# Matrix logarithm on one core: g and v handed to TensorE in two halves

## The chip, the cores and the metric

The kernel runs on one core of a Trainium2 chip. The metric is the device time of one execution, in microseconds (us), on that core. Engines are named PE (TensorE: matmuls, with PEld for its weight loads), DVE (VectorE), ACT (ScalarE), POOL (GpSimd) and SP (SyncE, which here only issues transfers). PSUM is the memory into which matmuls write; SBUF is the working memory.

## The reference

The input is x of shape 512 x 16 x 64 x 64: for each of 512 images, 16 matrices of 64 x 64. Four layers are added to x one after the other, each of a group-normalised x. Only the first matters here; it takes the logarithm of each matrix, mixes the 16 logarithms of an image, and takes the exponential:

```python
x = x + _L0_conv_ref(_gn(x), L0_conv_weights)
# _L0_conv_ref:
logs = _sym_matfunc(x, lambda w: jnp.log(jnp.maximum(w, EPS)))   # v f(w) v^T
mixed = jnp.einsum('ic,bcmn->bimn', w_sm, logs)
return _sym_matfunc(mixed, jnp.exp)
```

The three layers after it are convolutions over x.

## The kernel before, in words

Five stages run one after another: group statistics, logarithm (`spectral_log`), mixing, exponential, convolutions. The change is in the logarithm alone.

The logarithm is computed without eigenvalues, by 16 steps of products of symmetric matrices. The images are taken in 128 groups of four. A group is two lots (l = 0, 1); a lot is two images, and a tile of a lot is 128 partitions x 1024 float32: two images (b, 512 columns each) of 8 columns of matrices (j, 64 columns each), two matrices stacked on the partitions. A product of a lot is 64 matmuls of 64 x 64, two matrices stacked times two images times eight j.

One step k does, for each lot, in this chain:

1. PE: y = X X, into the PSUM tile `ps[l]`.
2. DVE, L543: G = h I + y, from PSUM to SBUF. It releases PE (semaphore `g_ready`) and POOL.
3. PE: G G, into `pg[l]`.
4. DVE, L547: V = d I + G G (`v_ready`).
5. PE: X V, into `ps[l]`.
6. ACT, L515: the next X is X V, scaled (`x_ready`), and the next step begins.

Beside the chain DVE adds G G to a running sum S (L553, after both V), and POOL adds or subtracts G to the other running sum (L392). In each step PE, DVE and ACT do lot 0 and then lot 1 of each number above, in that order, in queues written by hand.

Every fourth step (`SYM = 4`, so 4 of the 16) is longer: the product X V is held by ACT in `XV` (L513), PE also makes V X into `pg[l]`, for which it waits until DVE has added `pg[l]` to S (`v_summed`), and DVE writes the next X as the mean of the two (L560). On PE the steps are an inner loop of four within an outer loop of four; the extra product stands at the end of the outer loop's body. DVE and ACT have the 16 steps written out.

At the end of a group DVE joins the two sums (L567, L568), PE makes the next group's transposes and this group's last product (L98), DVE begins the next X (L534) and writes the result (L578).

The matmuls of a product are issued by `crossed_product` behind a `pe.nop`, which carries the wait. Its loop over j is outermost, so that the first 32 matmuls read and write columns of j = 0 to 3 of both images.

Of the kernel before, what the change touches and what calls it, by code (L numbers as in the profile page):

```python
# [7 lines left out]
ALU = mybir.AluOpType  # L8
# [7 lines left out]
CG = C // 2  # L16
LOT = 2
W = LOT * CG * N
LOTS = 2
BANK = 512  # L20
# [63 lines left out]
    return t.rearrange("b (g c) h w -> b (c h) g w", c=2)  # L84


def lot_product(pe, psum, lhsT, rhs):

    pe.nop(nofuse=True)
    for window in range(LOT):
        for j in range(CG):
            for half in range(2):
                b = (window + half) % LOT
                rows = slice(half * HALF, half * HALF + HALF)
                cols = slice(b * BANK + j * N, b * BANK + j * N + N)
                last = pe.matmul(psum[rows, cols], lhsT[rows, cols], rhs[rows, cols], start=True, stop=True)  # L98
    return last


def crossed_product(pe, psum, lhsT, rhs):

    pe.nop(nofuse=True)
    for j in range(CG):
        for b in range(LOT):
            for half in range(2):  # L110
                rows = slice(half * HALF, half * HALF + HALF)
                to = half ^ b
                there = slice(to * HALF, to * HALF + HALF)
                cols = slice(b * BANK + j * N, b * BANK + j * N + N)
                last = pe.matmul(psum[there, cols], lhsT[rows, cols], rhs[rows, cols], start=True, stop=True)  # L115
    return last
# [176 lines left out]
def spectral_log(nc, x, stats, logs):  # L293

    B = x.shape[0]
    GROUPS = B // (LOT * LOTS)
    STEPS = len(Plan.LOG_STEPS)  # L300
    LOG_EPS = math.log(LOG_FLOOR)
    SYM = 4
# [3 lines left out]
    with ExitStack() as ctx:  # L306
# [9 lines left out]
        ident = sb("log_ident", [P, W])  # L316
# [5 lines left out]
        X = sb("log_X", [P, LOTS, W])  # L322
        G = sb("log_G", [P, LOTS, W])
        V = sb("log_V", [P, LOTS, W])
# [5 lines left out]
        ps = [ctx.enter_context(nc.psum_tensor(f"log_ps{i}", [P, W], F32)) for i in range(LOTS)]  # L330
# [7 lines left out]
        product_ready = sems("log_product")  # L338
        g_ready = sems("log_g_ready")
# [10 lines left out]
        block = ctx.enter_context(nc.Block())  # L350

        CONSTS = 2
        XS = STEPS + 1


# [20 lines left out]
        @block.gpsimd  # L376
        def _(pool):
            build_identity(pool, ident, const_step, ident_ready)
            pool.wait_ge(ident_ready, 1)
            pool.tensor_scalar(half_constant[:, :], ident[:, :], 0.5 * constant, None, ALU.mult).then_inc(consts, 1)  # L380
            pool.tensor_scalar(floor[:, :], ident[:, :], LOG_EPS, None, ALU.mult).then_inc(consts, 1)  # L381
            for l in range(LOTS):
                pool.memset(credit[:, l:l + 1], 0.0).then_inc(stored[l], 1)
            pool.wait_ge(consts, CONSTS)

            def step(g, k):
                to = S[(k + 1) % 2]
                for l in range(LOTS):
                    pool.wait_ge(g_ready[l], g * STEPS + k + 1)
                    if k > 0:  # L390
                        pool.wait_ge(v_summed[l], g * STEPS + k)
                    pool.tensor_tensor(to[:, l, :], half_constant[:, :] if k == 0 else to[:, l, :], G[:, l, :],  # L392
                                       ALU.add if rows[k][3] else ALU.subtract).then_inc(g_summed[l], 1)

            def end(g):
                for l in range(LOTS):
                    pool.wait_ge(l_ready[l], g + 1)
                    pool.tensor_tensor(S[0][:, l, :], V[:, l, :], floor[:, :], ALU.add).then_inc(lf_ready[l], 1)

            with pool.Fori(0, GROUPS) as g:  # L400
                for k in range(STEPS):
                    step(g, k)
                end(g)
# [49 lines left out]
        @block.tensor  # L453
        def _(pe):
            pe.wait_ge(ident_ready, 1)

            def transpose(g, l):
                pe.wait_ge(xs_ready[l], g + 1)
                lot_product(pe, ps[l], xs[:, l], ident).then_inc(product_ready[l], 1)

            def steps(g):
                with pe.Fori(0, STEPS // SYM) as q:
                    with pe.Fori(0, SYM) as j:
                        for l in range(LOTS):
                            pe.wait_ge(x_ready[l], g * XS + q * SYM + j + 1)
                            crossed_product(pe, ps[l], X[:, l], X[:, l]).then_inc(product_ready[l], 1)
                        for l in range(LOTS):
                            pe.wait_ge(g_ready[l], g * STEPS + q * SYM + j + 1)
                            crossed_product(pe, pg[l], G[:, l], G[:, l]).then_inc(product_ready[l], 1)
                        for l in range(LOTS):  # L470
                            pe.wait_ge(v_ready[l], g * STEPS + q * SYM + j + 1)
                            crossed_product(pe, ps[l], X[:, l], V[:, l]).then_inc(product_ready[l], 1)
                    for l in range(LOTS):
                        pe.wait_ge(v_summed[l], g * STEPS + q * SYM + SYM)
                        crossed_product(pe, pg[l], V[:, l], X[:, l]).then_inc(product_ready[l], 1)

            def end(g, more):
                if more:
                    for l in range(LOTS):
                        pe.wait_ge(x_ready[l], g * XS + XS)  # L480
                        transpose(g + 1, l)
                for l in range(LOTS):
                    pe.wait_ge(x_ready[l], g * XS + XS)
                    pe.wait_ge(l_ready[l], g + 1)
                    lot_product(pe, pg[l], X[:, l], V[:, l]).then_inc(product_ready[l], 1)

            for l in range(LOTS):
                transpose(0, l)
            with pe.Fori(0, GROUPS - 1) as g:
                steps(g)  # L490
                end(g, True)
            steps(GROUPS - 1)
            end(GROUPS - 1, False)

# [34 lines left out]
        def _(dve):  # L529
# [7 lines left out]
            def step(g, k):  # L537
                h, d, _, _, weight = rows[k]
                for l in range(LOTS):
                    dve.wait_ge(product_ready[l], count_y(g, k))  # L540
                    if k > 0:
                        dve.wait_ge(g_summed[l], g * STEPS + k)
                    nc.vector.scalar_tensor_tensor(G[:, l, :], ident[:, :], h, ps[l][:, :],  # L543
                                                   ALU.mult, ALU.add).then_inc(g_ready[l], 1)
                for l in range(LOTS):
                    dve.wait_ge(product_ready[l], count_gg(g, k))
                    nc.vector.scalar_tensor_tensor(V[:, l, :], ident[:, :], d, pg[l][:, :],  # L547
                                                   ALU.mult, ALU.add).then_inc(v_ready[l], 1)
                to = S[k % 2]
                for l in range(LOTS):  # L550
                    if k > 0:
# [973 lines left out]
```

## Time and profile before

| | us |
|---|---|
| median of 3 runs | 27791.17 (27782.34 to 27796.05) |
| the profiled execution, its own time | 27786.92 |
| its span, first to last instruction | 27785.0 |

Busy time over that span: PE 23793.0 us (86%), DVE 21803.4 us (78%), POOL 12096.8 us (44%), ACT 8297.3 us (30%). The logarithm runs from about 350 us to about 18985 us, two thirds of the span. A share of the whole span mixes five stages, so the rows below are read inside the logarithm.

### The profile page before, as it was taken

What the parts mean: (1) busy time and instruction counts of PE and PEld (TensorE: products, weight loads), DVE (VectorE), ACT (ScalarE), POOL (GpSimd) and SP (SyncE); (2) the same over time, 40 slices, a digit from 0 to 9 for tenths busy, and PEclk for the clock granted to TensorE, in tenths of its full rate; (3) what the DMA queues carried; (4) which work ended last, traced back from release to release, by engine and by line L of the source; (5) the groups of instructions that cost most, each with busy time, mean ns of one, the idle gap of its engine ahead of it and who ended that gap; (6) DMA issues with size and microseconds to landing.
All of it is one profiled execution on the core that took longest, in us unless ns stands there. A gap on an engine that the chain in (4) does not pass through costs nothing. (4 is left out here: it accounts for less than half of the span.)

```text
span 27785.0 us, 2162331 instructions
## 1 busy us (share of the span) xinstructions
PE 23793.0 (86%) x1020938; PEld 19134.4 (69%) x1020938; DVE 21803.4 (78%) x24054; ACT 8297.3 (30%) x12290; POOL 12096.8 (44%) x7491
## 2 busy tenths in 40 slices
PE   4888888888888888888888888887799989999998
PEld 3888888888888888888888888884588833333333
DVE  8888888888888888888888888884466655555555
ACT  1222223222222223222222223221233333333333
POOL 2555555555555555555555555551255510000000
PEclk9999999999999999999999999998999999999999
DMA  5000000000000000000000000005888722211221
GB/s 204 18 17 19 19 19 15 19 19 19 18 17 19 19 19 15 19 19 19 17 17 19 19 19 15 19 19 231 246 163 163 163 52 50 48 48 48 49 50 46
DMA packets 3411801, 1414.71 MB, mean 51 GB/s; under 512 B 3288544, under 2 KB 3288864, under 8 KB 3387168
## 3 DMA queue, kind: packets, MB, share of 16 engines
q1 hardware_dynamic: 3411744, 1413.99, 20.2%
q8 instruction: 32, 0.52, 0.0%
q14 instruction: 25, 0.20, 0.0%
HBM read 809.67 MB, written 536.90 MB: 48 GB/s over the span
## 5 line engine op out<-in xcount | busy, mean ns | idle before, releaser
L392 POOL TENSOR_TENSOR log_S<-log_S,log_G 128x1024 f32<-128x1024 f32 x3840 | 9039.8, 2376 | 6985.8 <-DVE log_G L543 6985.8
L515 ACT ACTIVATE log_X<-log_ps 128x1024 f32<-128x1024 f32 x3072 | 3147.8, 1025 | 10472.2 <-PE log_ps L115 10314.8
L115 PE MATMUL log_pg<-log_G 64*64 64x64 f32 x262144 | 4766.8, 223 | 1252.6 <-DVE log_G L543 1251.8
L543 DVE SCALAR_TENSOR_TENSOR log_G<-log_ident,log_ps 128x1024 f32<-128x1024 f32 x4096 | 4817.0, 1217 | 1046.7 <-PE log_ps L115 1046.7
L115 PEld LDWEIGHTS log_pg<-log_G 64*64 64x64 f32 x262144 | 4385.3, 137 | 1630.2 <-issue 1474.0
L547 DVE SCALAR_TENSOR_TENSOR log_V<-log_ident,log_pg 128x1024 f32<-128x1024 f32 x4096 | 4827.5, 1219 | 543.4 <-PE log_pg L115 543.4
L115 PE MATMUL log_ps<-log_V,log_X 64*64 64x64 f32 x262144 | 4736.8, 222 | 589.3 <-DVE log_V L547 586.7
L115 PEld LDWEIGHTS log_ps<-log_V,log_X 64*64 64x64 f32 x262144 | 4359.3, 136 | 960.4 <-issue 805.9
L115 PE MATMUL log_ps<-log_X 64*64 64x64 f32 x262144 | 4463.4, 221 | 612.9 <-ACT log_X L515 370.4
L115 PEld LDWEIGHTS log_ps<-log_X 64*64 64x64 f32 x262144 | 4199.1, 134 | 877.2 <-issue 831.6
L553 DVE SCALAR_TENSOR_TENSOR log_S<-log_pg,log_S 128x1024 f32<-128x1024 f32 x3840 | 4510.0, 1216 | 0.0
L1194 PE MATMUL net_ps<-net_PAD,net_main 128*128 128x512 f32 x6144 | 3016.5, 634 | 292.1 <-POOL net_PAD L1097 292.1
L1194 PEld LDWEIGHTS net_ps<-net_PAD,net_main 128*128 128x128 f32 x6144 | 1137.5, 196 | 1912.4 <-issue 1566.0
L1091 POOL COPY net_PAD<-net_PAD 128x16 f32<-128x16 f32 x512 | 109.8, 215 | 4903.7 <-ACT net_PAD L1240 4903.6
L513 ACT ACTIVATE log_XV<-log_ps 128x1024 f32<-128x1024 f32 x1024 | 1049.2, 1025 | 2611.4 <-PE log_ps L115 2557.0
L504 ACT ACTIVATE log_xs<-log_xin,log_stat 128x64 f32<-128x64 f32 x4096 | 1553.8, 429 | 13.4 <-POOL log_floor L381 13.4
L1202 PE MATMUL net_ps<-net_PAD,net_circ 32*32 32x512 f32 x12288 | 1454.0, 602 | 0.0
L560 DVE SCALAR_TENSOR_TENSOR log_X<-log_pg,log_XV 128x1024 f32<-128x1024 f32 x1024 | 1206.3, 1220 | 221.9 <-PE log_pg L115 221.9
L892 ACT ACTIVATE exp_E<-exp_ps 128x512 f32<-128x512 f32 x1536 | 834.2, 601 | 1651.3 <-PE exp_ps L151 1651.0
L1366 DVE TENSOR_TENSOR net_X<-net_ps,net_X 128x1024 f32<-128x1024 f32 x256 | 313.6, 1225 | 1232.6 <-PE net_ps L1194 1232.6
L151 PE MATMUL exp_ps<-exp_E 64*64 64x64 f32 x65536 | 1161.2, 221 | 68.4 <-issue 54.1
L151 PEld LDWEIGHTS exp_ps<-exp_E 64*64 64x64 f32 x65536 | 1101.5, 134 | 115.7 <-issue 110.0
(158 smaller groups left out, 20168.2 us busy)
## 6 DMA issues: line engine op xcount, KB each, us to landing
stat_X<-in_x SPq DMA_DIRECT2D x64, 2048.0 KB, 10.7
log_xin<-in_x SPq DMA_DIRECT2D x512, 256.0 KB, 3.2
logs<-log_F SPq DMA_DIRECT2D x512, 256.0 KB, 3.4
mix_src<-logs SPq DMA_DIRECT2D x64, 2048.0 KB, 12.9
mixed<-mix_dst SPq DMA_DIRECT2D x64, 2048.0 KB, 7.3
exp_M<-mixed SPq DMA_DIRECT2D x512, 256.0 KB, 4.5
exp_XR<-in_x SPq DMA_DIRECT2D x512, 256.0 KB, 4.1
x<-exp_OUT SPq DMA_DIRECT2D x512, 256.0 KB, 4.1
```

The source lines that it names most:

```text
L115: last = pe.matmul(psum[there, cols], lhsT[rows, cols], rhs[rows, cols], start=True, stop=True)
L151: last = pe.matmul(psum[there, out], lhsT[rows, cols], rhs[rows, cols], start=True, stop=True)
L392: pool.tensor_tensor(to[:, l, :], half_constant[:, :] if k == 0 else to[:, l, :], G[:, l, :], ALU.add if rows[k][3] else ALU.subtract).the ...
L504: ins = nc.scalar.activation(xs[:, l, cols], xin[:, l, cols], ACT.Identity, bias=stat[:, l, b, CG + j:CG + j + 1], scale=stat[:, l, b, j:j ...
L513: nc.scalar.mul(XV[:, l, :], ps[l][:, :], 0.5 * rows[k][2]).then_inc(xv_held[l], 1)
L515: nc.scalar.mul(X[:, l, :], ps[l][:, :], rows[k][2]).then_inc(x_ready[l], 1)
L543: nc.vector.scalar_tensor_tensor(G[:, l, :], ident[:, :], h, ps[l][:, :], ALU.mult, ALU.add).then_inc(g_ready[l], 1)
L547: nc.vector.scalar_tensor_tensor(V[:, l, :], ident[:, :], d, pg[l][:, :], ALU.mult, ALU.add).then_inc(v_ready[l], 1)
L553: nc.vector.scalar_tensor_tensor(to[:, l, :], pg[l][:, :], weight, half_constant[:, :] if k == 0 else to[:, l, :], ALU.mult, ALU.add).then ...
L560: nc.vector.scalar_tensor_tensor(X[:, l, :], pg[l][:, :], 0.5 * rows[k][2], XV[:, l, :], ALU.mult, ALU.add).then_inc(x_ready[l], 1)
L1194: last = pe.matmul(outs[r], main[r][:, j - 1, dx, :], pads[r][:, 1:1 + BLOCKS, dx:dx + N], start=(dx == 0), stop=(dx == TAPS - 1))
L1202: pe.matmul(outs[r][there], circ[rows, j - 1, dx, there], pads[r][rows, first:first + BLOCKS, dx:dx + N], start=False, stop=False)
```

## The change

DVE writes G and V of a lot in two instructions each instead of one: first the columns of j = 0 to 3 of both images, then those of j = 4 to 7. Each raises its semaphore by one, so that the counts of `g_ready` and `v_ready` double. PE issues each `crossed_product` in two parts of 32 matmuls, each behind its own `nop`. In G G and in X V the first part waits for the first half of G or V, and the second part for the second half. In X X and V X the second part has no wait of its own. POOL waits for both halves of G and does its addition in one instruction as before. Step, sums, order of lots and buffers stay as they are.

```diff
+def halves_of(t, part):
+    return t.rearrange("p (b n) -> p b n", b=LOT)[:, :, part * BANK // 2:(part + 1) * BANK // 2]
...
-def crossed_product(pe, psum, lhsT, rhs):
+def crossed_product(pe, psum, lhsT, rhs, part):
     pe.nop(nofuse=True)
-    for j in range(CG):
+    for j in range(part * CG // 2, (part + 1) * CG // 2):
...
+        PARTS = 2
...
-                    pool.wait_ge(g_ready[l], g * STEPS + k + 1)
+                    pool.wait_ge(g_ready[l], PARTS * (g * STEPS + k + 1))
...
                             pe.wait_ge(x_ready[l], g * XS + q * SYM + j + 1)
-                            crossed_product(pe, ps[l], X[:, l], X[:, l]).then_inc(product_ready[l], 1)
+                            crossed_product(pe, ps[l], X[:, l], X[:, l], 0)
+                            crossed_product(pe, ps[l], X[:, l], X[:, l], 1).then_inc(product_ready[l], 1)
                         for l in range(LOTS):
-                            pe.wait_ge(g_ready[l], g * STEPS + q * SYM + j + 1)
-                            crossed_product(pe, pg[l], G[:, l], G[:, l]).then_inc(product_ready[l], 1)
+                            pe.wait_ge(g_ready[l], PARTS * (g * STEPS + q * SYM + j) + 1)
+                            crossed_product(pe, pg[l], G[:, l], G[:, l], 0)
+                            pe.wait_ge(g_ready[l], PARTS * (g * STEPS + q * SYM + j) + 2)
+                            crossed_product(pe, pg[l], G[:, l], G[:, l], 1).then_inc(product_ready[l], 1)
                         for l in range(LOTS):
-                            pe.wait_ge(v_ready[l], g * STEPS + q * SYM + j + 1)
-                            crossed_product(pe, ps[l], X[:, l], V[:, l]).then_inc(product_ready[l], 1)
+                            pe.wait_ge(v_ready[l], PARTS * (g * STEPS + q * SYM + j) + 1)
+                            crossed_product(pe, ps[l], X[:, l], V[:, l], 0)
+                            pe.wait_ge(v_ready[l], PARTS * (g * STEPS + q * SYM + j) + 2)
+                            crossed_product(pe, ps[l], X[:, l], V[:, l], 1).then_inc(product_ready[l], 1)
                     for l in range(LOTS):
                         pe.wait_ge(v_summed[l], g * STEPS + q * SYM + SYM)
-                        crossed_product(pe, pg[l], V[:, l], X[:, l]).then_inc(product_ready[l], 1)
+                        crossed_product(pe, pg[l], V[:, l], X[:, l], 0)
+                        crossed_product(pe, pg[l], V[:, l], X[:, l], 1).then_inc(product_ready[l], 1)
...
-                    nc.vector.scalar_tensor_tensor(G[:, l, :], ident[:, :], h, ps[l][:, :],
-                                                   ALU.mult, ALU.add).then_inc(g_ready[l], 1)
+                    for part in range(PARTS):
+                        nc.vector.scalar_tensor_tensor(halves_of(G[:, l, :], part), halves_of(ident[:, :], part), h,
+                                                       halves_of(ps[l][:, :], part),
+                                                       ALU.mult, ALU.add).then_inc(g_ready[l], 1)
...
-                    nc.vector.scalar_tensor_tensor(V[:, l, :], ident[:, :], d, pg[l][:, :],
-                                                   ALU.mult, ALU.add).then_inc(v_ready[l], 1)
+                    for part in range(PARTS):
+                        nc.vector.scalar_tensor_tensor(halves_of(V[:, l, :], part), halves_of(ident[:, :], part), d,
+                                                       halves_of(pg[l][:, :], part),
+                                                       ALU.mult, ALU.add).then_inc(v_ready[l], 1)
```

## Rows read from the trace of the kernel before

**Rows 1.** The page's first part: busy us, share of span, instructions.

```profile
PE 23793.0 (86%) x1020938; PEld 19134.4 (69%) x1020938; DVE 21803.4 (78%) x24054; ACT 8297.3 (30%) x12290; POOL 12096.8 (44%) x7491
```

**Rows 2.** Busy time by window, inside the logarithm: length, engines, granted clock, DMA.

```profile
10000.00:15000.00 5000.00, 4309.16 (x237716) 4018.40 (x237710) 4475.37 (x3851) 1490.05 (x2204) 2762.81 (x1169) 0.99 0.08 18
```

**Rows 3.** The page's costliest groups: busy us, mean ns; idle before, releaser.

```profile
L392 POOL TENSOR_TENSOR log_S<-log_S,log_G 128x1024 f32<-128x1024 f32 x3840 | 9039.8, 2376 | 6985.8 <-DVE log_G L543 6985.8
L515 ACT ACTIVATE log_X<-log_ps 128x1024 f32<-128x1024 f32 x3072 | 3147.8, 1025 | 10472.2 <-PE log_ps L115 10314.8
L115 PE MATMUL log_pg<-log_G 64*64 64x64 f32 x262144 | 4766.8, 223 | 1252.6 <-DVE log_G L543 1251.8
L543 DVE SCALAR_TENSOR_TENSOR log_G<-log_ident,log_ps 128x1024 f32<-128x1024 f32 x4096 | 4817.0, 1217 | 1046.7 <-PE log_ps L115 1046.7
...
L547 DVE SCALAR_TENSOR_TENSOR log_V<-log_ident,log_pg 128x1024 f32<-128x1024 f32 x4096 | 4827.5, 1219 | 543.4 <-PE log_pg L115 543.4
L115 PE MATMUL log_ps<-log_V,log_X 64*64 64x64 f32 x262144 | 4736.8, 222 | 589.3 <-DVE log_V L547 586.7
...
L553 DVE SCALAR_TENSOR_TENSOR log_S<-log_pg,log_S 128x1024 f32<-128x1024 f32 x3840 | 4510.0, 1216 | 0.0
...
L560 DVE SCALAR_TENSOR_TENSOR log_X<-log_pg,log_XV 128x1024 f32<-128x1024 f32 x1024 | 1206.3, 1220 | 221.9 <-PE log_pg L115 221.9
```

**Rows 4.** Timeline of a plain step: start, length, engine, instructions merged, idle before.

```profile
10012.65 2.35 DVE L543 SCALAR_TENSOR_TENSOR log_G<-log_ident,log_ps 128x1024 f32<-128x1024 f32 x2 [0.59 <-PE log_ps L115]
10013.95 4.70 POOL L392 TENSOR_TENSOR log_S<-log_S,log_G 128x1024 f32<-128x1024 f32 x2 [3.10 <-DVE log_G L543]
...
10014.01 2.29 PE L115 MATMUL log_pg<-log_G 64*64 64x64 f32 x128 [0.53 <-DVE log_G L543]
10015.23 2.35 DVE L547 SCALAR_TENSOR_TENSOR log_V<-log_ident,log_pg 128x1024 f32<-128x1024 f32 x2 [0.24 <-PE log_pg L115]
...
10016.60 2.29 PE L115 MATMUL log_ps<-log_V,log_X 64*64 64x64 f32 x128 [0.30 <-DVE log_V L547]
10017.50 2.35 DVE L553 SCALAR_TENSOR_TENSOR log_S<-log_pg,log_S 128x1024 f32<-128x1024 f32 x2
10017.82 2.15 ACT L515 ACTIVATE log_X<-log_ps 128x1024 f32<-128x1024 f32 x2 [4.99 <-PE log_ps L115]
10019.10 2.04 PEld L115 LDWEIGHTS log_ps<-log_X 64*64 64x64 f32 x128 [0.35 <-issue]
10019.14 2.14 PE L115 MATMUL log_ps<-log_X 64*64 64x64 f32 x128 [0.24 <-ACT log_X L515]
...
10020.44 2.35 DVE L543 SCALAR_TENSOR_TENSOR log_G<-log_ident,log_ps 128x1024 f32<-128x1024 f32 x2 [0.59 <-PE log_ps L115]
```

**Rows 5.** Timeline of the fourth step after it, up to the next step's G.

```profile
10028.24 2.35 DVE L543 SCALAR_TENSOR_TENSOR log_G<-log_ident,log_ps 128x1024 f32<-128x1024 f32 x2 [0.60 <-PE log_ps L115]
...
10032.20 2.29 PE L115 MATMUL log_ps<-log_V,log_X 64*64 64x64 f32 x128 [0.30 <-DVE log_V L547]
10033.10 2.35 DVE L553 SCALAR_TENSOR_TENSOR log_S<-log_pg,log_S 128x1024 f32<-128x1024 f32 x2
...
10034.56 2.20 PE L115 MATMUL log_pg<-log_X,log_V 64*64 64x64 f32 x128
...
10035.86 2.36 DVE L560 SCALAR_TENSOR_TENSOR log_X<-log_pg,log_XV 128x1024 f32<-128x1024 f32 x2 [0.42 <-PE log_pg L115]
...
10037.23 2.29 PE L115 MATMUL log_ps<-log_X 64*64 64x64 f32 x128 [0.48 <-DVE log_X L560]
10038.54 2.35 DVE L543 SCALAR_TENSOR_TENSOR log_G<-log_ident,log_ps 128x1024 f32<-128x1024 f32 x2 [0.32 <-PE log_ps L115]
```

**Rows 6.** Timeline cut to single pieces: one product of 64, lot 1's G.

```profile
10008.80 1.16 PE L115 MATMUL log_ps<-log_V,log_X 64*64 64x64 f32 x64 [0.30 <-DVE log_V L547]
...
10013.78 1.21 DVE L543 SCALAR_TENSOR_TENSOR log_G<-log_ident,log_ps 128x1024 f32<-128x1024 f32 x1
```

**Rows 7.** Timeline of DVE in the exponential, 128x512 from PSUM.

```profile
20002.96 0.68 DVE L904 SCALAR_TENSOR_TENSOR exp_R<-exp_ps,exp_R 128x512 f32<-128x512 f32 x1
20003.56 2.48 DVE L908 SCALAR_TENSOR_TENSOR exp_C<-exp_ps,exp_c 128x512 f32<-128x512 f32 x4
20005.95 2.48 DVE L913 SCALAR_TENSOR_TENSOR exp_E<-exp_ps,exp_R 128x512 f32<-128x512 f32 x4
```

**Rows 8.** PE's weight loads in the exponential: a loop's last product, its next first.

```profile
20008.54 0.59 PEld L151 LDWEIGHTS exp_ps<-exp_E 64*64 64x64 f32 x32
...
20009.35 0.38 PEld L151 LDWEIGHTS exp_ps<-exp_E 64*64 64x64 f32 x14 [0.22 <-issue]
```

**Rows 9.** First steps of two groups: timeline, then windows (PE clock third from last).

```profile
10117.28 3.32 PE L115 MATMUL log_pg<-log_G 64*64 64x64 f32 x128 [2.23 <-DVE log_G L543]
...
14191.27 2.29 PE L115 MATMUL log_pg<-log_G 64*64 64x64 f32 x128 [2.23 <-DVE log_G L543]
...
10117.00:10121.00 4.00, 3.72 (x153) 3.75 (x157) 2.85 (x4) 0.00 (x0) 3.78 (x2) 0.60 0.93 208
14191.00:14195.00 4.00, 3.44 (x195) 3.21 (x195) 3.77 (x5) 0.00 (x0) 3.80 (x2) 1.00 0.93 207
```

## The prediction, made before the run

> **What bounds the kernel now.** I began with the page's busy shares. PE is busy for 86% of the span and DVE for 78% [rows 1], but these mix five stages. A window inside the logarithm shows 4309 us of PE and 4475 us of DVE in 5000 [rows 2]: DVE 90%, PE 86%, neither full. So I looked for idle time in the costliest groups. DVE waits 1046.7 us before G and 543.4 us before V, each time for PE; PE waits 1252.6 us before G G and 589.3 us before X V, each time for DVE [rows 3]. Two nearly full engines that wait for each other point to a chain. G counts 4096 instructions of one lot, so there are 2048 steps; L560 counts 1024, so 512 of them are long [rows 3].
>
> The timeline shows the chain. A plain step lasts 7.79 us from G to G (10012.65 to 10020.44), and the G after that comes 7.80 us later (10028.24) [rows 4, 5]. For lot 0: G starts at 0 (10012.65) and takes 1.22 us, G G starts at 1.36, V at 2.58, X V at 3.95, ACT's X at 5.17, X X at 6.49, the next G at 7.79 [rows 4]. Each begins about 0.15 us after the end of the one before it; only X X comes later, for a reason below. In the same step DVE has six instructions with starts about 1.13 us apart (lot 1's G starts at 10013.78 [rows 6]), so 6.8 us of work in 7.8. What ends last is lot 0's chain, and DVE has 0.59 us idle before G and 0.24 before V [rows 4].
>
> **The change, part by part.** All times now count from lot 0's first G.
>
> *The halves on DVE.* No row of the logarithm has a 128x512 instruction of this form, but the exponential has: 0.68 us each from PSUM, four of them in 2.48 us, and the next four 2.39 us after the first [rows 7]. So starts of halves lie 2.39 / 4 = 0.60 us apart. These four are what G or V of two lots becomes. Below, starts could not lie closer than 0.53 us: that is what 512 elements cost (1.13 for 1024 less 0.60 for 512). Above, if none began before the last had ended, 0.68. I take 0.60, the row with the same shape, operands and release. Eight halves take 4.78 us in place of 4 x 1.13 = 4.52 us: +0.26 us of DVE per step.
>
> The Trainium skill (VectorE: DVE Perf Modes, "The TRN2 errata") says that each instruction pays a fixed latency, that many small tiles pay it each time, and gives 120 cycles plus the elements for PSUM to SBUF at 0.96 GHz: 0.66 us for a half, as an estimate. The trace agrees that a split costs, but with 0.60 against 1.13 us it is 0.07 us a piece.
>
> *What they hand over.* G G begins after the first half: 0.68 + 0.14 = 0.82 instead of 1.36 (the 0.14 is from G's end at 10013.87 to 10014.01 [rows 4]). One product of 64 matmuls takes 1.16 us, of which the last one's depth is 0.22 [rows 3, 6]; 32 take 0.47 + 0.22. The second half of G ends at 0.60 + 0.68 = 1.28, its matmuls run from 1.42 to 2.11. V could start at 2.17, but DVE is with lot 1's G until 4 x 0.60 = 2.39. So V starts at 2.39, gains 0.19 and not the whole 0.54: the stall before V goes, and DVE itself is late next. V's halves start at 2.39, 2.99, 3.59 and 4.18; the sums S at 4.78 and 5.91; DVE is free at 7.04.
>
> *From V to the next G.* Lot 0's X V ends at 2.99 + 0.68 + 0.14 + 0.69 = 4.50, and ACT's X (1.03 us [rows 3], begun 0.06 later) would be ready at 5.6. But PE has lot 1's X V first: its last half follows V's half at 4.18, begins at 4.18 + 0.68 + 0.14 = 5.00 and ends at 5.69. X X of lot 0 then starts after PE's own loop end. Before, X X came 0.25 us after the end of lot 1's X V (18.89 to 19.14) and 0.30 after lot 0's X on ACT (18.84), twice the usual 0.15, so PE's loop and not ACT set it; its weight loads were idle 0.35 us [rows 4]. In the exponential, where the loop's last product has 32 matmuls, that idle is 0.22 [rows 8]: 0.13 less. So the gap is between 0.12 and 0.25; I take 0.17, nearer to the row with 32. X X starts at 5.86.
>
> *Two parts of one product without a wait.* X X of both lots takes 2.14 us with a `nop` in its middle, where 2 x 0.94 + 0.22 = 2.10 would do: a seam costs 0.04 us [rows 4]; in V X it costs 0.10 (2.20 us) [rows 5]. I take 0.04. X X of lot 0 takes 1.20 us, to 7.06. G follows a product by 0.15 (10011.34 + 1.16 = 12.50 to 12.65, the same form at 10019.14 and 10020.44). The next G is at 7.21 instead of 7.80: **0.59 us per plain step**.
>
> *The register work for the doubled counts* on PE and POOL costs nothing where PE waits for a half anyway: G G has 0.1 us between first part's end (1.29) and second half's arrival (1.42). *POOL* waits for both halves, 1.28 instead of 1.22, and then adds for 4.70 us [rows 4]; it is done at 6.1 and G of the next step needs it at 7.21.
>
> *The long step.* S of lot 0 starts at 8 x 0.60 = 4.78 instead of 4.86 (10033.10) and V X waits for its end: 4.78 + 1.22 + 0.14 = 6.14. Before, V X started at 6.32 behind PE's own X V [rows 5]. With one seam it ends at 7.34, X on DVE starts 0.14 later at 7.48 and ends at 8.70; lot 1's V X follows S at 7.13, runs from 7.27 to 8.47. X X started 0.15 us after X's end and 0.47 us after lot 1's V X [rows 5]; the one gives 8.85, the other 8.94, and I take 8.90. With X X 1.20 and 0.15, G is at 10.25 instead of 10.30: 0.05 us, between 0.10 gained and, with seams of 0.10, 0.05 lost. The cover that stalls gave is gone here: the sum S, which PE now waits for, stood behind PE before.
>
> *The sum.* Plain steps, 2048 - 512 = 1536 (a group's first step has the same chain): 1536 x 0.59 = 906 us. Long steps: 512 x 0.05 = 26 us. Together 932. The profiled execution took 27787 us, 4 us below the median of the runs, which is nothing: **26855 us**, 3.4% less. With the gap at 0.12 and 0.10 saved per long step the gain is 1034 (26753); with 0.25, seams of 0.10 and 0.05 lost, 1536 x 0.45 - 26 = 665 (27122). A floor: all of DVE's idle time before G and V, 1590 us, less the added 0.26 x 2048 = 532, is 1058 us (26729).
>
> At a group's first step PE has been idle 2.23 us before G G; in one such step the granted clock then fell to half (0.60 mean over 4 us, G G 3.32 us), in another it did not (2.29 us) [rows 9]. The half brings G G 0.54 us sooner after that gap. If the clock fell less often, up to 1 us per group, 128 us, would come on top; I count nothing.
>
> **The rivals.**
>
> *The sequencer takes part of it.* Each wait on a doubled count has register work before it. If that stands bare by 0.12 us before X V's last half, with the gap of 0.25 and seams of 0.10, a plain step gains 0.33 and a long one loses 0.10: 507 - 51 = 456 us, 27331. For it: PE's loop end already costs 0.25. Against: the exponential runs 32-matmul products behind waits with 0.22 between loads.
>
> *The halves do not overlap on DVE (slower).* If a half starts only when the one before has ended, 0.68 apart, the chain grows by 7 x 0.08 = 0.56, so a plain step gains only 0.03, while each long step has S 8 x 0.08 = 0.64 later and loses 0.59: 302 - 46 = 256 us more, 28043. Gain and loss meet where 1536 x 7d + 512 x 8d = 932, d = 0.063, so at 0.66 us between starts. Against it: 2.39 us for four [rows 7], and whole ones overlap too. For it: there the SBUF side of a half is one run of columns, here it is two.
>
> *It does what it says and nothing comes of it.* At that same 0.66 us plain steps gain 0.15 and long ones lose 0.45: 27787. This is what the 120 cycles plus elements of the Trainium skill (VectorE: DVE Perf Modes, "The TRN2 errata") would give if no instruction hid them; by 0.60 us [rows 7] the trace does not agree.
>
> *More.* The clock stays up in the first steps, or the loop gap vanishes: 26600 to 26740.
>
> **How the numbers follow.** Forecast (26740 to 27130) 0.62; sequencer (27130 to 27340) 0.18; no change 0.06; slower 0.09; more 0.05. The likeliest case gives 26855. The range from 26720 to 27330 leaves out the slower, the unchanged and most of "more", under 2 in 10. Forecast, sequencer and more are faster by over 0.2%, which is about what a measurement can tell from no change: 0.85; same 0.06; slower 0.09.
>
> **What would show it.** Halves at 0.68 us, starts 0.60 apart, and about 7.2 us from G to G; DVE's idle before V gone and before G from 0.59 to about 0.1 us; PE waiting some 0.1 us between the parts of G G; long steps at 10.2 to 10.3. Wrong would be starts of 0.66 or more, a gap before X X that grew, idle time between parts of X X above 0.1, or a lower granted clock within the steps.

## The result and the profile after

The changed kernel takes 26675.43 us (median of 4 runs, 26667.21 to 26682.39), the kernel before beside it 27791.68 us (median of 4): a ratio of 0.9599, with a 95% interval of 0.9582 to 0.9615. That is 1116 us gained, where 932 were forecast; 26675 lies 45 us below the range. The profiled execution's span went from 27785.0 to 26665.3 us.

The page's first part and one window inside the logarithm, of the changed kernel (beside [rows 1, 2]):

```profile
PE 24317.1 (91%) x1020938; PEld 20145.6 (76%) x1020938; DVE 22127.5 (83%) x32246; ACT 8295.1 (31%) x12290; POOL 12081.3 (45%) x7491
```

```profile
10000.00:15000.00 5000.00, 4732.51 (x252841) 4564.54 (x252837) 4857.80 (x6440) 1581.95 (x2340) 2939.34 (x1245) 1.00 0.09 20
```

DVE is now busy for 97% of the window (it was 90%), PE for 95% (86%), and the mean granted clock in it is 1.00 (0.99). DVE's work grew by 22127.5 - 21803.4 = 324 us over the span.

The costliest groups, beside [rows 3] (G is L558, V L564, S L571, the long step's X L578):

```profile
L400 POOL TENSOR_TENSOR log_S<-log_S,log_G 128x1024 f32<-128x1024 f32 x3840 | 9027.9, 2372 | 5892.6 <-DVE log_G L558 5892.6
...
L121 PE MATMUL log_pg<-log_G 64*64 64x64 f32 x262144 | 5092.8, 223 | 216.7 <-DVE log_G L558 215.1
L558 DVE SCALAR_TENSOR_TENSOR log_G<-log_ident,log_ps 128x512 f32<-128x512 f32 x8192 | 5077.3, 682 | 191.3 <-PE log_ps L121 141.3
L121 PE MATMUL log_ps<-log_V,log_X 64*64 64x64 f32 x262144 | 5093.7, 223 | 3.7 <-issue 3.7
L564 DVE SCALAR_TENSOR_TENSOR log_V<-log_ident,log_pg 128x512 f32<-128x512 f32 x8192 | 5061.4, 678 | 1.4 <-PE log_pg L121 1.4
...
L571 DVE SCALAR_TENSOR_TENSOR log_S<-log_pg,log_S 128x1024 f32<-128x1024 f32 x3840 | 4501.6, 1212 | 0.0
...
L121 PE MATMUL log_pg<-log_X,log_V 64*64 64x64 f32 x65536 | 1173.9, 221 | 225.0 <-DVE log_S L571 225.0
...
L578 DVE SCALAR_TENSOR_TENSOR log_X<-log_pg,log_XV 128x1024 f32<-128x1024 f32 x1024 | 1206.2, 1219 | 166.4 <-PE log_pg L121 166.4
```

Read the last columns against [rows 3]. DVE waited 1046.7 us before G and now waits 191.3; before V 543.4, now 1.4. PE waited 1252.6 us before G G and now waits 216.7; before X V 589.3, now 3.7. In the plain steps the waits that the change aimed at are gone, on both engines: what is left before G G is nearly all in the groups' first steps, 1.69 us in each. One wait came, as the prediction said: in the long steps PE now waits for the sum S before V X, 225.0 us in all.

The timeline of a plain step and of the long step behind it (start, length, engine; idle time is shown in brackets, and very short idle times are merged away), beside [rows 4, 5]:

```profile
10012.51 2.48 DVE L558 SCALAR_TENSOR_TENSOR log_G<-log_ident,log_ps 128x512 f32<-128x512 f32 x4
...
10013.34 2.49 PE L121 MATMUL log_pg<-log_G 64*64 64x64 f32 x128
10013.87 4.70 POOL L400 TENSOR_TENSOR log_S<-log_S,log_G 128x1024 f32<-128x1024 f32 x2 [2.50 <-DVE log_G L558]
10014.91 2.47 DVE L564 SCALAR_TENSOR_TENSOR log_V<-log_ident,log_pg 128x512 f32<-128x512 f32 x4
...
10015.73 2.49 PE L121 MATMUL log_ps<-log_V,log_X 64*64 64x64 f32 x128
...
10017.30 2.35 DVE L571 SCALAR_TENSOR_TENSOR log_S<-log_pg,log_S 128x1024 f32<-128x1024 f32 x2
10018.27 1.02 ACT L529 ACTIVATE log_X<-log_ps 128x1024 f32<-128x1024 f32 x1 [0.17 <-PE log_ps L121]
...
10018.35 2.25 PE L121 MATMUL log_ps<-log_X 64*64 64x64 f32 x128
...
10019.66 2.48 DVE L558 SCALAR_TENSOR_TENSOR log_G<-log_ident,log_ps 128x512 f32<-128x512 f32 x4
...
10024.45 2.34 DVE L571 SCALAR_TENSOR_TENSOR log_S<-log_pg,log_S 128x1024 f32<-128x1024 f32 x2
...
10025.81 2.29 PE L121 MATMUL log_pg<-log_X,log_V 64*64 64x64 f32 x128 [0.44 <-DVE log_S L571]
...
10027.12 2.36 DVE L578 SCALAR_TENSOR_TENSOR log_X<-log_pg,log_XV 128x1024 f32<-128x1024 f32 x2 [0.32 <-PE log_pg L121]
...
10028.53 1.68 PE L121 MATMUL log_ps<-log_X 64*64 64x64 f32 x89 [0.42 <-DVE log_X L578]
10029.84 0.69 DVE L558 SCALAR_TENSOR_TENSOR log_G<-log_ident,log_ps 128x512 f32<-128x512 f32 x1 [0.36 <-PE log_ps L121]
```

The plain step takes 19.66 - 12.51 = 7.15 us, the long one 29.84 - 19.66 = 10.18. G's four halves take 2.48 us, as in the exponential [rows 7], and V begins 2.40 after G with no idle time before it.

### The profile page after: what moved, and what is told of

Same layout as the page of the kernel before. It is cut to its first block and busy times, and to the rows that moved or that the text cites. A ratio compares the mean times of both kernels' runs of the same rounds, so it can differ in the third digit from the quotient of the medians.

```text
span 26665.3 us, 2180763 instructions
## 1 busy us (share of the span) xinstructions
PE 24317.1 (91%) x1020938; PEld 20145.6 (76%) x1020938; DVE 22127.5 (83%) x32246; ACT 8295.1 (31%) x12290; POOL 12081.3 (45%) x7491
## 5 line engine op out<-in xcount | busy, mean ns | idle before, releaser
L121 PE MATMUL log_pg<-log_G 64*64 64x64 f32 x262144 | 5092.8, 223 | 216.7 <-DVE log_G L558 215.1
L558 DVE SCALAR_TENSOR_TENSOR log_G<-log_ident,log_ps 128x512 f32<-128x512 f32 x8192 | 5077.3, 682 | 191.3 <-PE log_ps L121 141.3
L121 PE MATMUL log_ps<-log_V,log_X 64*64 64x64 f32 x262144 | 5093.7, 223 | 3.7 <-issue 3.7
L564 DVE SCALAR_TENSOR_TENSOR log_V<-log_ident,log_pg 128x512 f32<-128x512 f32 x8192 | 5061.4, 678 | 1.4 <-PE log_pg L121 1.4
L121 PEld LDWEIGHTS log_pg<-log_G 64*64 64x64 f32 x262144 | 4805.5, 134 | 313.4 <-issue 230.6
L121 PE MATMUL log_ps<-log_X 64*64 64x64 f32 x262144 | 4604.9, 221 | 430.3 <-DVE log_X L578 162.2
L121 PEld LDWEIGHTS log_ps<-log_V,log_X 64*64 64x64 f32 x262144 | 4805.9, 134 | 92.4 <-issue 4.0
L121 PEld LDWEIGHTS log_ps<-log_X 64*64 64x64 f32 x262144 | 4311.3, 134 | 723.9 <-issue 651.4
L571 DVE SCALAR_TENSOR_TENSOR log_S<-log_pg,log_S 128x1024 f32<-128x1024 f32 x3840 | 4501.6, 1212 | 0.0
L527 ACT ACTIVATE log_XV<-log_ps 128x1024 f32<-128x1024 f32 x1024 | 1048.8, 1024 | 2282.7 <-PE log_ps L121 2282.7
L121 PE MATMUL log_pg<-log_X,log_V 64*64 64x64 f32 x65536 | 1173.9, 221 | 225.0 <-DVE log_S L571 225.0
L578 DVE SCALAR_TENSOR_TENSOR log_X<-log_pg,log_XV 128x1024 f32<-128x1024 f32 x1024 | 1206.2, 1219 | 166.4 <-PE log_pg L121 166.4
L121 PEld LDWEIGHTS log_pg<-log_X,log_V 64*64 64x64 f32 x65536 | 1078.6, 134 | 320.2 <-issue 280.3
```

The costliest lines, as they stand in the source:

```text
L527: nc.scalar.mul(XV[:, l, :], ps[l][:, :], 0.5 * rows[k][2]).then_inc(xv_held[l], 1)
L558: nc.vector.scalar_tensor_tensor(halves_of(G[:, l, :], part), halves_of(ident[:, :], part), h, halves_of(ps[l][:, :], part), ALU.mult, ALU ...
L564: nc.vector.scalar_tensor_tensor(halves_of(V[:, l, :], part), halves_of(ident[:, :], part), d, halves_of(pg[l][:, :], part), ALU.mult, ALU ...
L571: nc.vector.scalar_tensor_tensor(to[:, l, :], pg[l][:, :], weight, half_constant[:, :] if k == 0 else to[:, l, :], ALU.mult, ALU.add).then ...
L578: nc.vector.scalar_tensor_tensor(X[:, l, :], pg[l][:, :], 0.5 * rows[k][2], XV[:, l, :], ALU.mult, ALU.add).then_inc(x_ready[l], 1)
```

## The experiments

All were run beside the kernel before, and each kernel is the changed kernel with one edit. "Plain step", "long step" and "first steps" are from G to G over all groups, worked out from the starts of all G instructions in the trace of one execution: medians, and for a group's first step the mean, without the run's first group. The kernel before was timed again beside each set: 27794.8 us beside a, b, c and d, 27799.5 beside e, f, g and h, 27803.5 beside a2, b2, c2 and i. The ratios are to these.

| kernel | us | ratio to before, 95% | plain | long | first steps |
|---|---|---|---|---|---|
| before | 27791.7 | | 7.80 | 10.31 | 8.40 |
| changed | 26675.4 | 0.9599 [0.9582, 0.9615] | 7.16 | 10.17 | 7.22 |
| a_parts_only | 28001.1 | 1.0075 [1.0059, 1.0092] | 7.93 | 10.44 | 8.12 |
| a2_parts_only | 27807.3 | 1.0002 [0.9992, 1.0011] | 7.80 | 10.30 | 8.44 |
| b_g_halves | 27333.5 | 0.9835 [0.9818, 0.9851] | 7.60 | 10.11 | 7.66 |
| b2_g_halves | 27388.7 | 0.9850 [0.9834, 0.9867] | 7.60 | 10.10 | 7.65 |
| c_v_halves | 27272.1 | 0.9811 [0.9795, 0.9828] | 7.43 | 10.44 | 7.92 |
| c2_v_halves | 27173.5 | 0.9773 [0.9756, 0.9789] | 7.36 | 10.37 | 7.48 |
| d_no_early | 28178.3 | 1.0139 [1.0122, 1.0156] | 7.99 | 10.50 | 8.52 |
| e_first_step_only | 27902.3 | 1.0036 [1.0022, 1.0050] | 7.93 | 10.44 | 7.30 |
| f_all_but_first | 26820.5 | 0.9647 [0.9630, 0.9663] | 7.16 | 10.17 | 8.46 |
| g_quarters | 27590.9 | 0.9925 [0.9908, 0.9941] | 7.59 | 10.69 | 7.62 |
| h_short_sum | 26664.9 | 0.9591 [0.9575, 0.9607] | 7.16 | 10.14 | 7.21 |
| i_two_steps | 32950.0 | 1.1856 [1.1836, 1.1876] | 9.97 | 15.12 | 10.78 |

**Is it the early start?** In d the halves stay, and PE waits for the second one at once:

```diff
-    pe.wait_ge(g_ready[l], PARTS * (g * STEPS + q * SYM + j) + 1)
+    pe.wait_ge(g_ready[l], PARTS * (g * STEPS + q * SYM + j) + 2)
```

(and the same for `v_ready`).

> DVE writes G and V in halves, but PE waits for both halves before the first part. Theory: the split itself costs, 0.06 us per handover of lot 0 and more for lot 1, which DVE reaches later: plain step 7.86 to 7.98 us, long step 0.18 longer, 27950 to 28160 us. Rival (shorter instructions help by themselves, by releasing sooner or filling DVE better): under 27700 us.

It took 28178 us, 1.4% more than before and 18 above what was expected. Splitting by itself costs; the whole gain is the early start. From d to the changed kernel a plain step falls from 7.99 to 7.16. The timeline of d shows the old waits back in place:

```profile
9988.85 2.48 DVE L558 SCALAR_TENSOR_TENSOR log_G<-log_ident,log_ps 128x512 f32<-128x512 f32 x4 [0.59 <-PE log_ps L121]
...
9990.29 2.36 PE L121 MATMUL log_pg<-log_G 64*64 64x64 f32 x128 [0.59 <-DVE log_G L558]
9991.51 2.48 DVE L564 SCALAR_TENSOR_TENSOR log_V<-log_ident,log_pg 128x512 f32<-128x512 f32 x4 [0.17 <-PE log_pg L121]
...
9992.94 2.36 PE L121 MATMUL log_ps<-log_V,log_X 64*64 64x64 f32 x128 [0.29 <-DVE log_V L564]
```

**What do the two parts on PE cost?** In a, G and V are whole again and PE keeps two parts; so that PE's counts still hold, the whole one raises its semaphore by two:

```diff
-    for part in range(PARTS):
-        nc.vector.scalar_tensor_tensor(halves_of(G[:, l, :], part), ...).then_inc(g_ready[l], 1)
+    nc.vector.scalar_tensor_tensor(G[:, l, :], ident[:, :], h, ps[l][:, :], ...).then_inc(g_ready[l], PARTS)
```

(and the same for V). In a2 the whole one raises it by one, and both of PE's waits ask for the same count `g * STEPS + q * SYM + j + 1`.

> PE issues every product in two parts with the waits of the changed kernel, but DVE writes G and V whole and raises their semaphores by two at once. Theory (the gain is the early start, and a seam between two parts costs nothing): plain step 7.80 us and long step 10.3 as before, first steps of groups mostly above 8.6 us, 27790 us within 60. Rival (a seam or its register work costs 0.04 to 0.10 us, as the prediction took it): three seams in lot 0's chain, 0.1 to 0.3 us per step, 28000 to 28400 us.

> PE in two parts and DVE whole, as in the first run of this kind, but each whole G and V raises its semaphore by one as before the change, and both parts of a product wait for that same count. Theory (the 206 us of the first run came from raising a semaphore by two, for which DVE's wait becomes an instruction of its own and each G and V starts 0.065 us later; the seams are free): plain step 7.80 us, 27790 us within 60. Rival (the seams cost it): plain step 7.93 us as there, 28000 us.

a lost 0.75%, against its theory, and a2 nothing (1.0002). So the parts, the second `nop` and the second wait are free, and what a paid was the raise by two. The two also differ in that only a multiplies PE's counts by two, but the loss does not lie on PE: from G to G G both take 1.37 us, and V comes 2.66 us after G in a and 2.59 in a2. The groups by line show where (busy, mean ns, idle before); first a, then a2:

```profile
L561 DVE SCALAR_TENSOR_TENSOR log_V<-log_ident,log_pg 128x1024 f32<-128x1024 f32 x4096 | 4821.6, 1219 | 637.5 <-PE log_pg L121 637.5
L557 DVE SCALAR_TENSOR_TENSOR log_G<-log_ident,log_ps 128x1024 f32<-128x1024 f32 x4096 | 4817.5, 1218 | 1169.0 <-PE log_ps L121 1159.2 <-issue 9.8
```

```profile
L561 DVE SCALAR_TENSOR_TENSOR log_V<-log_ident,log_pg 128x1024 f32<-128x1024 f32 x4096 | 4827.5, 1219 | 547.8 <-PE log_pg L121 547.8
L557 DVE SCALAR_TENSOR_TENSOR log_G<-log_ident,log_ps 128x1024 f32<-128x1024 f32 x4096 | 4817.1, 1217 | 1055.2 <-PE log_ps L121 1055.2
```

DVE's idle time before G and V is 637.5 + 1169.0 = 1806.5 us in a and 1603.0 in a2: 203.5 us more, and the times differ by 194. In the trace an instruction that raises by two no longer carries its own wait; the wait is an instruction ahead of it (on average DVE ran 82 waits by themselves in a group of a, 26 in a2), and each G and V that follows a wait starts some 0.065 us later (7.93 - 7.80 over two such waits in the chain of a step). Over all steps that would be more than 203.5; a's first steps give some back (8.12 against 8.44), of which more below. An experiment with this edit therefore measures its own edit too: b, c, e and f hold it where they have a whole G or V.

**One of the two alone.** b has G in halves and V whole, c the reverse; b2 and c2 are the same two with the whole one raising by one, as in a2.

```diff
-    for part in range(PARTS):
-        nc.vector.scalar_tensor_tensor(halves_of(V[:, l, :], part), ...).then_inc(v_ready[l], 1)
+    nc.vector.scalar_tensor_tensor(V[:, l, :], ident[:, :], d, pg[l][:, :], ...).then_inc(v_ready[l], PARTS)
```

> Only G in halves, V whole with its semaphore raised by two. Theory (chain of lot 0, DVE starts 0.60 us apart for halves): V starts at 2.39 instead of 2.58, X X at 6.1 to 6.3 instead of 6.49, plain step 7.5 to 7.6 us, the long step about 0.15 shorter, and the clock no longer falls in a group's first step, as G G comes 0.54 us sooner there: 27200 to 27350 us. Rival (each handover gives half of the gain): 27230 us and first steps as before.

> Only V in halves, G whole with its semaphore raised by two. Theory: V starts at 2.58 as before, its last half at 4.38 instead of the whole one of lot 1 at 3.72, X V of lot 1 ends at 5.9 instead of 6.24, plain step 7.35 us, long step as before, the clock still falls in most first steps: 27050 to 27150 us. Gains of this and of the kernel with only G in halves add up to about the whole. Rival (each handover gives half of the gain): 27230 us.

> Only G in halves; V whole, raising its semaphore by one. Theory: 0.065 us per step less than the first run of this kind (27333 us), so plain step 7.53 us, 27200 us within 50. Rival (raising by two cost nothing): 27330 us.

> Only V in halves; G whole, raising its semaphore by one. Theory: plain step 7.36 us in place of 7.425, the clock falls in 50 to 80 of the first steps, 27140 to 27180 us; the gains of G alone and of V alone then add up to about 1230, some 10% more than the whole, as DVE is nearly full when both are in halves. Rival (raising by two cost nothing): 27270 us.

b came as expected. c, with 27272 us, missed its 27050 to 27150; its theory had left out the raise by two. c2 met its time by luck: the clock fell in 12 first steps and not in 50 to 80, which saved some tens of us, and the last stage took 76 us more, as shown below. The plain step of b2 equals that of b (7.60), with V 2.40 us after G in both: with G early, V's wait is not what sets the step, and the raise by two costs nothing there, against my theory. c2 is 0.06 us per step below c, where G's wait is on the chain. But b2's total is 55 us above b's, with equal steps; the intervals of the two overlap. Two queue rows, of b and then of b2, and a window over the last stage (after the exponential, 20480 matmuls in both) show that this is elsewhere:

```profile
q14 instruction: 26, 0.21, 0.0%
```

```profile
q14 instruction: 170, 1.39, 0.0%
```

```profile
21801.00:27321.00 5520.00, 4976.09 (x20480) 1789.26 (x20480) 3104.55 (x6495) 1801.64 (x2496) 514.98 (x2071) 0.95 0.20 49
```

```profile
21792.00:27384.00 5592.00, 4997.27 (x20480) 1793.63 (x20480) 3114.92 (x6495) 1801.81 (x2496) 517.56 (x2071) 0.95 0.20 48
```

In b2 the last stage, whose code nobody touched, takes 72 us longer, and 144 more packets of instructions were fetched; c2 shows the same 170 packets and 5598 us for that stage. By their times in the trace, 159 packets of that queue fall into this stage in b2, and 14 in b. In b2 DVE idles there for 56.7 us with nothing to wait for but the issue of its next instruction (57.5 in c2), and in b it never does. So waiting for instructions is most of the 72 us; why these two kernels fetch them anew and the others do not was not tried. With these 72 us taken out, G alone gains about 480 us (27803.5 - 27388.7 + 72 = 487 by b2, 461 by b) and V alone 27803.5 - 27173.5 + 76 = 706 (76 = 5598 less 5522 for that stage in the changed kernel): together some 1170 to 1190, where both at once give 1116. By the table the plain steps add up exactly (0.20 + 0.44 = 0.64) and the long ones nearly (0.21 - 0.06 against 0.14). What both remove is in the first steps: 0.75 + 0.92 = 1.67 us where both at once give 1.18, which over 128 groups is 63 us.

**Is the rest the clock in the groups' first steps?** e has halves in a group's first step only (`if k == 0`), f in all others (`if k > 0`); elsewhere G and V are whole.

> Halves only in the first of a group's 16 steps, whole G and V with semaphores raised by two in the others. Theory (PE's shorter wait before the first G G keeps its clock up): first steps about 7.2 us instead of 8.41 on average, none with the clock at half, so 1.2 x 128 = 155 us less: 27640 us. Rival (the clock stays up because PE is busier in the steps before, or by where the group's length puts the wait): first steps still fall in most groups and gain 0.6 us each, 77 us: 27710 us.

> Halves in all steps but the first of a group. Theory (PE's wait of 2.23 us before the first G G brings the clock down): the clock falls again in more than half of the groups, first steps 8.4 us on average, 1.2 x 128 = 155 us more than the changed kernel: 26830 us. Rival (busier steps keep the clock up): first steps 7.8 us, 77 us more: 26750 us.

e took 27902.3 us and not the 27640 of its theory, because its other 15 steps hold the raise by two (plain step 7.93, as in a). Its first steps came down to 7.30 us, near the 7.2 forecast, where a has 8.12. f took 26820.5 us, 145 more than the changed kernel, with the same plain and long steps: the first steps alone carry it. Two kinds of first step in f, by windows of 4 us from G's start (the granted clock is the third figure from the end), and G G in the second of them:

```profile
6025.71:6029.71 4.00, 2.29 (x128) 2.12 (x129) 3.69 (x5) 0.00 (x0) 2.71 (x2) 1.00 0.95 212
...
6301.23:6305.23 4.00, 2.64 (x100) 2.67 (x104) 2.87 (x4) 0.00 (x0) 2.71 (x2) 0.62 0.95 212
```

```profile
6302.59 3.45 PE L121 MATMUL log_pg<-log_G 64*64 64x64 f32 x128 [2.23 <-DVE log_G L563]
```

The same place in the changed kernel:

```profile
6108.90:6112.90 4.00, 3.17 (x172) 3.15 (x175) 4.00 (x8) 0.00 (x0) 2.64 (x2) 1.00 0.95 212
```

```profile
6109.73 2.49 PE L121 MATMUL log_pg<-log_G 64*64 64x64 f32 x128 [1.69 <-DVE log_G L558]
```

PE idles 2.23 us before G G where PE waits for a whole G, and 1.69 us where it waits for a half. By the records of the granted clock in the trace, the clock fell to its lower level (1.2 of 2.4 GHz) for a part of the step in 79 of 127 first steps before, in 79 in f, and in none after. The kernels divide cleanly: with a longest wait of 2.2 to 2.3 us for G in the table of waits (before, a, a2, c, c2, d, f) there are 12 to 80 such steps, with 1.6 to 1.7 us (changed, b, b2, e, g, h) none to 2. These are counts of one execution each. Why a kernel with the long gap has 12 (c2), 22 (a), 49 (c) or 75 to 80 of them was not settled.

**Are halves the right size, and what bounds now?** g hands on quarters:

```diff
-        PARTS = 2
+        PARTS = 4
```

(with the columns and matrices of a part divided by 4, and a wait ahead of each part of G G and X V).

> G and V in four instructions each, products in four parts of 16 matmuls. Theory (with halves DVE is nearly full, and each further instruction costs it 0.06 to 0.07 us): starts of quarters 0.33 us apart, DVE 16 x 0.33 + 2 x 1.13 = 7.6 us per plain step, which is then the bound; long step 0.5 longer than with halves: about 27600 us, slower than the changed kernel. Rival (the chain is the bound and each handover gets shorter again): under 26500 us.

A step takes 7.59 us. The group of G's quarters shows why:

```profile
L560 DVE SCALAR_TENSOR_TENSOR log_G<-log_ident,log_ps 128x256 f32<-128x256 f32 x16384 | 5602.4, 413 | 149.3 <-PE log_ps L121 148.2
```

DVE is busy for 5602.4 us with G, against 5077.3 in halves and 4817.0 whole [rows 3], and has hardly any idle time left to pay with. With quarters DVE is the bound: its two sums begin 5.31 us after G and take 2.27, which makes 7.58 of the 7.59. Queue 14 also fetched 658 packets here, five in each group of the logarithm, but DVE shows no wait for issue, and the plain steps take 7.59 us with a fetch and without.

h takes work off DVE and leaves the chain alone: lot 1's sum covers 64 of its 1024 columns, except in a group's first step, so that most of that sum is left out.

```diff
+    c = W if l == 0 or k == 0 else N
-    nc.vector.scalar_tensor_tensor(to[:, l, :], pg[l][:, :], weight, ...)
+    nc.vector.scalar_tensor_tensor(to[:, l, 0:c], pg[l][:, 0:c], weight, ...)
```

> As the changed kernel, but DVE adds to the sum S of lot 1 only 64 of 1024 columns in all steps but a group's first (that part of the sum is left out). DVE has about 1 us less work per step. Theory (lot 0's chain through eight halves, X V, PE's loop end and X X still sets the step; DVE is full only because the two came out alike): plain step 7.15 us and long step 10.2 as before, 26675 us within 60. Rival (DVE's total work is the bound): plain step about 6.2 to 6.6 us, 25000 to 25800 us.

26664.9 us: no change that can be measured. The group of G in h:

```profile
L558 DVE SCALAR_TENSOR_TENSOR log_G<-log_ident,log_ps 128x512 f32<-128x512 f32 x8192 | 5077.2, 682 | 1588.2 <-PE log_ps L121 1581.4
```

What DVE no longer does comes back as idle time before G (1588.2 against 191.3). In the changed kernel the chain of lot 0 still sets the step; DVE, with 4.79 us from the first half to the first sum and 2.27 for the two sums, 7.06 us of work in 7.16, is only just covered by it.

**Can PE's loop end be halved?** i puts two steps into one turn of PE's loop:

```diff
-    with pe.Fori(0, SYM) as j:
+    with pe.Fori(0, SYM // 2) as pair:
+        for j in (pair * 2, pair * 2 + 1):
```

> As the changed kernel, with two steps in the body of PE's inner loop, so that every second X X follows without a loop's end. Theory (X X waits for PE's loop end and not for ACT): X X about 0.1 us earlier in those steps, half of the plain steps at 7.06 to 7.10 us, 50 to 80 us less: 26600 us. Rival (PE's longer program is no longer held and is loaded again in each group): more instruction packets than 58 in the run, idle PE in each group, slower than 26700 us.

The time rose by 18.6%. The queue row and four rows of PE's timeline in i:

```profile
q8 instruction: 4880, 79.95, 1.1%
```

```profile
10026.95 3.95 PE L121 MATMUL log_ps<-log_X 64*64 64x64 f32 x126 [3.87 <-issue]
...
10037.89 0.97 PE L121 MATMUL log_ps<-log_V,log_X 64*64 64x64 f32 x51 [1.73 <-issue]
...
10055.26 2.49 PE L121 MATMUL log_ps<-log_V,log_X 64*64 64x64 f32 x128
10057.78 2.35 PE L121 MATMUL log_ps<-log_X 64*64 64x64 f32 x128
```

Queue 8 fetched 32 packets of instructions in the changed kernel and 4880 here, and PE stands still in the middle of products with nothing to wait for but the issue of its next instruction. A part of the rise is the clock that falls behind these pauses: over the window 10000 to 15000 us the mean granted clock is 0.92, against 1.00 in the changed kernel.

By the rows' counts a group's code on PE in the changed kernel is 3 x 128 matmuls of a step, 128 of V X and 256 of the group's end, each with a weight load: 2 x 768 = 1536 instructions, waits and register work not counted. It is held over 128 groups. In i the packets come to 38 a group. By their times they fall in every one of the four turns of the outer loop: three in its first step, three in its second, none in its third, three in its fourth. So the two steps of the inner loop, 2 x 768 = 1536 instructions, are held for their second turn; with V X the outer loop has 2 x 896 = 1792, and these are fetched anew in each turn. The Trainium skill (Runtime: NRT & Kernel Launch, "Instruction fetch mechanics") gives TensorE room for 2048 instructions and says that a taken branch to a page outside the current window of two pages must wait for a fetch. The trace agrees that such a branch can wait; it does not agree with either size, as 1536 were held, which is more than two pages (512 instructions, an estimate from the Trainium skill's figures), and 1792 were not, some 1850 with the waits and register instructions that the trace has. What sets the limit was not tried.

The smaller loop end that i was to show is there in the steps without a fetch, the third of each four. X X follows X V after 0.03 us (10057.78 - 10055.26 - 2.49), in place of 0.13 to 0.14, and the step takes 7.06 us in 439 of 504 cases, in place of 7.16. So PE's loop end costs 0.10 us of each plain step of the changed kernel, as the theory said, though its 26600 us was missed; 7.06 is also all of DVE's work in a step.

## Why the forecast was right in kind and too small

**The mechanism came as forecast, step by step.** From G's start, forecast and measured (plain step at 10012.51): G G at 0.82 and 0.83; G G's second half at 1.42 and 1.43 (median over the plain steps); V at 2.39 and 2.40; the end of lot 1's X V at 5.69 and 5.71; X X at 5.86 and 5.84; the next G at 7.21 and 7.15. In the long step V X came at 6.14 and 6.15. Halves take 0.68 us with starts 0.60 apart, so the two rivals at 0.66 and 0.68 fell, and with them the 0.66 us of the Trainium skill (VectorE: DVE Perf Modes, "The TRN2 errata") as a price for halves that follow each other without a wait. The stall that "goes" before V did go (543.4 to 1.4 us), and DVE became nearly full.

**The sequencer takes part of it: fell.** a2 has all of PE's doubled waits and parts, for a ratio of 1.0002. The doubled counts, which a2 leaves out, are in the changed kernel, and there X V's last half ends within 0.02 us of the forecast.

**Where the 184 us that were missing are.** Per group, the forecast removed 12 x 0.59 + 4 x 0.05 = 7.28 us. The table gives for 11 plain steps 0.64 each, for the first step 8.40 - 7.22 = 1.18, for three long steps 0.14 each, and the fourth long step, which runs into the next group, fell from 20.31 to 20.12 with the group's end: 7.04 + 1.18 + 0.42 + 0.19 = 8.83 us. The difference, 1.55 us x 128 = 198 us, has three parts (932 + 198 = 1130 in the logarithm; the stages after it took some 8 us longer, and the span shows 1120):

- *"I count nothing" for the clock in the first steps.* Beyond the 0.64 of any plain step, a first step gained 1.18 - 0.64 = 0.54 us, x 128 = 69 us. This is the step that failed in kind: the row with 2.23 us of idle time and a lower clock was in front of me [rows 9], and I looked at one step with and one without it instead of counting them. 79 of 127 would have given 8.40 - 7.80 = 0.60 us per group. e and f show the term on the chip; f alone puts it back. Without these 69 us the time would have been 26744, inside the range. It is the case that stood as "more", with a chance of 0.05.
- *The plain step, 0.05 too small, x 12 x 128 = 77 us.* Two prices that I set above nothing cost less: the seam (0.04, measured 0: X X to G takes 19.66 - 18.35 = 1.31 us, against 1.30 in one piece before, 10019.14 to 10020.44 [rows 4]) and the gap before X X (0.17; measured 18.35 - 15.73 - 2.49 = 0.13, of which i shows 0.10 to be the loop's end). One went the other way, 0.02 at the end of X V. The second `nop` follows no wait and shows no time.
- *The long step, 0.05 forecast, 0.14 in the median, with the fourth 0.10 on average more than forecast: 4 x 0.10 x 128 = 51 us.* The seam again, X X 0.03 earlier than taken (10028.53 is 8.87 after G), and a baseline of 10.30 from one row where the median is 10.31; the fourth's end, where the groups meet, was not taken apart.

**The floor was no floor.** The range ended at 26720, 9 us below it. I took DVE's idle time of 1590 us less 532 us of added work as the most that could be gained, 1058, and the kernel gained more. The 532 were counted from start to start, the idle time from an instruction's end to the next start, and these are two rulers: behind a stall an instruction also loses the 0.08 us by which it would have overlapped the one before it (1.22 us long, 1.13 between starts [rows 4, 6]). The groups of G and V grew by 10138.7 - 9644.5 = 494 us; the stall before V went in every step, and its overlap came back, 0.08 x 2048 = 164 us; that leaves 330, near the 324 by which DVE's busy time rose. With 324 the floor would have been 1590 - 324 = 1266. By one ruler it closes: DVE's idle time over the span fell from 27785.0 - 21803.4 = 5981.6 to 26665.3 - 22127.5 = 4537.8 us, which is 1443.8, its busy time rose by 324.1, and the difference of 1119.7 is the change of the span.

**The raise by two, the extra packets in the last stage and those of the loop of two steps** are findings of the experiments; none of them is in the changed kernel. The loop's end of 0.10 us is. No kernel tried here beats it measurably.

## What to carry to other kernels

Where two nearly full engines wait for each other through whole tiles, handing on halves pays as long as the second engine's added start costs fit into the idle time that goes; quarters no longer did here, so count the added work of the fuller engine before cutting finer. An idle gap ahead of a burst of matmuls has a second price if the clock falls in it: count over all groups how often it does, not in one or two of them. When an upper bound is made from idle and busy time, take both from the same view, and in experiments raise semaphores by one and compare the instruction packets before a difference of a few tens of us is put down to the edit.

## What the runs showed of the hardware that was not expected

- A vector instruction that raises its semaphore by two lost its built-in wait: about 0.065 us at each start behind a wait, 203.5 us of idle time in all (a against a2; 82 waits by themselves in a group against 26).
- A `nop` between two parts of a product, with no wait on it, cost nothing (a2, 1.0002).
- TensorE's granted clock fell in 79 of 127 places where it had idled 2.23 us (f), and in none where it had idled 1.69 us after the same steps (changed kernel). Over all kernels it was 12 to 80 of 127 against none to 2.
- The same last stage took 5520 us with 26 packets of instructions on queue 14 and 5592 to 5598 us with 170 (b against b2 and c2), though its code is the same; DVE idled there for about 57 us for the issue of its instructions, and never in b.
- Loops on PE of 1536 matmuls and weight loads were held from turn to turn (the group loop of the changed kernel, the inner loop of i); a loop of 1792 was fetched anew in each turn, with 4880 packets (79.95 MB) in place of 32 and 18.6% more time (i).
- The end of a loop on PE cost 0.10 us ahead of the next product (i: 0.03 us from X V to X X in place of 0.14, a step of 7.06 us in place of 7.16).
